# A fused decoder layer's engine orders and PSUM banks: from a slot table and a ring to written-out lists

**Profiler page.** How to read it: one execution, slowest core, us unless ns; L and a number is a source line. 1 busy time by engine, 2 the same in 40 slices (tenths; PEclk the granted TensorE clock), 3 DMA queues, 4 the chain that set the end, 5 groups by cost and what they waited for, 6 DMA issues and landing times.

```text
span 414.7 us, 6650 instructions
## 1 busy us (share of the span) xinstructions
PE 327.0 (79%) x2088; PEld 227.1 (55%) x2088; DVE 233.7 (56%) x808; ACT 171.7 (41%) x552; POOL 202.2 (49%) x274
## 2 busy tenths in 40 slices
PE   3767999799999869979778969594685734997970
PEld 2344655556865547757456847473563623554860
DVE  2235556744375776965766956756946730426243
ACT  1334477576267565347366246630232100342000
POOL 1114656666475554498856379840053061000774
PEclk9989999999999999998999998998899885999995
DMA  7999900010000000000000003233005005023453
GB/s 287 402 371 314 337 1 2 0 40 1 2 0 2 2 1 2 0 13 27 7 5 2 2 1 118 80 115 115 2 3 173 1 1 134 27 77 103 102 146 107
DMA packets 18182, 32.37 MB, mean 78 GB/s; under 512 B 4185, under 2 KB 12116, under 8 KB 17508
## 3 DMA queue, kind: packets, MB, share of 16 engines
q1 hardware_dynamic: 15652, 28.70, 20.1%
q0 software_dynamic: 2496, 3.25, 3.3%
HBM read 26.82 MB, written 8.84 MB: 86 GB/s over the span
## 4 chain that ended last, share of the span: by engine, by line
PE 33%; DVE 26%; POOL 14%; issue 11%; ACT 8%; DMA 6%; POOLq 1%; ACTq 0%; DVEq 0%; SPq 0%
PE psum L600 24%; PE psum L609 6%; POOL expert_rows L1639 4%; DMA region_b<-expert_out,slot_gather 3%; POOL region_t L1607 2%; POOL region_t L1606 2%; PE psum L710 2%; ACT region_t L1021 1%; ACT region_r L960 1%; POOL rstd L1594 1%; DVE bn_stats L1154 1%; DVE neg_max L1243 1%; ACT region_h L960 1%; DVE q_rope_tmp L1225 1%; DVE q_chunk L1230 1%
## 5 line engine op out<-in xcount | busy, mean ns | idle before, releaser
L1607 POOL TENSOR_SCALAR region_t<-region_t,prob_rsums 128x256 f32<-128x256 f32 x64 | 59.7, 932 | 0.0
L1606 POOL TENSOR_SCALAR region_t<-region_t,prob_rsums 128x128 f32<-128x128 f32 x64 | 41.6, 650 | 26.4 <-DVE prob_rsums L1237 26.1
L600 PE MATMUL psum<-region_c,region_h 128*128 128x512 f32 (+1 forms) x128 | 47.7, 620 | 2.6 <-issue 1.8
L1653 POOL DMA_INDIRECT region_b<-expert_out,slot_gather x20 | 20.2, 1012 | 45.9 <-DMA expert_out<-region_h 40.1
L1639 POOL DMA_INDIRECT expert_rows<-h_moe,slot_scatter x32 | 33.6, 1051 | 18.4 <-DVE slot_scatter L1485 11.4
L710 PE MATMUL psum<-region_h,region_b 128*128 128x256 f32 x128 | 39.6, 392 | 0.0
L1019 ACT ACTIVATE region_t<-psum,neg_max 128x128 f32<-128x128 f32 x64 | 24.0, 376 | 35.8 <-DVE neg_max L1243 35.8
L609 PE MATMUL psum<-consts,region_t 128*128 128x128 f32 x192 | 31.9, 276 | 0.0
L600 PE MATMUL psum<-w_folded_out,region_g 128*128 128x256 f32 (+1 forms) x136 | 31.6, 384 | 0.4 <-ACT region_g L960 0.4
L1021 ACT ACTIVATE region_t<-psum,neg_max 128x256 f32<-128x256 f32 x64 | 30.9, 482 | 0.0
L600 PE MATMUL psum<-region_t,region_h 128*64 128x256 f32 (+1 forms) x256 | 28.5, 344 | 0.5 <-ACT region_t L960 0.2
(11 more groups left out here) (212 smaller groups left out, 705.5 us busy)
## 6 DMA issues: line engine op xcount, KB each, us to landing
region_b<-in_expert_w_dram SPq DMA_DIRECT2D x10, 384.0 KB, 4.3
region_a<-in_fold_w_dram SPq DMA_DIRECT2D x3, 1152.0 KB, 9.9
region_a<-in_expert_w_dram SPq DMA_DIRECT2D x9, 384.0 KB, 10.5
expert_out<-region_h SPq DMA_DIRECT2D x8, 256.0 KB, 2.1
region_c<-in_expert_w_dram SPq DMA_DIRECT2D x5, 384.0 KB, 4.9
side_inputs<-in_expert_w_dram SPq DMA_DIRECT2D x4, 384.0 KB, 4.2
expert_rows<-region_g SPq DMA_DIRECT2D x10, 132.5 KB, 12.2
region_h<-expert_rows SPq DMA_DIRECT2D x5, 256.0 KB, 4.6
```

The lines of the kernel that those rows point to most:

```text
L600: return nc.tensor.matmul(out_, lhsT, rhs, start=first, stop=last)
L1606: g.tensor_scalar(pr[:, 0:P], pr[:, 0:P], rsum[:, hn, 0:1], None, ALU.mult)
L1607: g.tensor_scalar(pr[:, P:3 * P], pr[:, P:3 * P], rsum[:, hn, 1:2], None, ALU.mult).then_inc(sg["probs_normed"], 1)
L1653: g.indirect_dma_start(out=gbuf[:, n, :], out_offset=None, in_=y_dram, in_offset=bass.IndirectOffsetOnAxis(ap=gath[:, t, k:k + 1], axis=0) ...
```

**Starting point.**

- median of 3 runs: 417.63 us (417.37 to 417.95)
- the profiled execution's own time: 416.45 us
- its span: 414.7 us
- mean granted TensorE clock: 0.946
- TensorE matmul / VectorE / GpSimd / ScalarE busy: 327.0 / 233.7 / 202.2 / 171.7 us

**Computes.**

```python
# per batch b; h = layernorm(x)
fused = h @ w_kv_a                          # 256 x (192 + 64 + 64)
q  = rmsnorm(fused[:, :192]) @ w_qb         # 16 heads x (128 + 64), the 64 get rope
kv = rmsnorm(fused[:, 192:256]) @ w_kvb     # 16 heads x (128 + 128)
probs = softmax(causal(q_full @ k_full.T / sqrt(192)))
x += (probs @ v) @ w_o                      # attention, 16 heads
x += int8 SmoothQuant expert: gate_up = fside[b], down = ctx[b] on layernorm(x)
# then, over all batches: h = layernorm(x)
# router: sigmoid scores, 3 of 8 groups, 4 of 32 experts, 40 slots an expert
# x += sum of the chosen experts' silu(h Wg) * (h Wu) @ Wd, weighted,
#      + a shared expert of the same form
```

**Patch.** The plan, the slot table, the split into two orders and the ring are gone. Four text lists give each engine's steps, one word a step; the n-th word of a kind is the n-th step of that kind, so the order within a kind is kept, and different kinds stand in any order on each engine. In TensorE's list the digits behind a colon name the PSUM bank of each tile that the step fills. Semaphore counts follow from the lists. The statistics tile of the layer norms gets a second copy, and two waits are added for the new orders (ScalarE's first x_qscale behind the last latT on TensorE, VectorE's s_silu behind the s_mul before). The SyncE queue's list of transfers and every step's arithmetic stay.

```diff
-SLOT = ("scores", "exp", "*pv", "*q", 0, "rope", "probsT", "max", "norm", 1, "*probsT", "qT", "pv", 2, "q", 3, "*qT")
-SPLIT = ("q", "qT", "probsT", "pv", "hT", "fused", "latT", "prepM", "x_T", "x_back", "x_qT", "x_mm",
-         "x_back2", "x_qT2", "x_mm2", "r_T", "r_logit")
...
-FILL = (
-    ("x_stats", ("r_groups", 2)), ("x_norm", ("r_best", 2)), ("x_T", ("r_choose", 2)),
-    ("x_scale", ("s_gate", 0)), ("x_scale", ("s_up", 0)), ("x_scale", ("r_weights", 2)),
-    ("x_back", ("s_silu", 0)), ("x_back", ("s_mul", 0)), ("x_back", ("r_pos", 2)), ("x_qscale", ("s_down", 0)),
-    ("x_qscale", ("s_gate", 1)), ("x_qscale", ("r_slots", 2)), ("x_round", ("s_silu", 1)),
-    ("x_tanh", ("s_up", 1)), ("x_tanh", ("s_gate", 2)), ("x_smooth2", ("s_add", 0)), ("x_scale2", ("s_mul", 1)),
-    ("x_back2", ("s_down", 1)), ("x_round2", ("s_silu", 2)), ("x_round2", ("s_add", 1)), ("x_mm2", ("s_up", 2)),
-    ("r_norm", ("s_mul", 2)), ("r_logit", ("s_down", 2)), ("r_logit", ("s_gate", 3)), ("r_pos", ("s_up", 3)),
-    ("r_slots", ("s_add", 2)), ("r_slots", ("s_silu", 3)), ("r_slots", ("s_down", 3)),
...
-def plan():
-    places = [[] for _ in range(4 * NHU + 200)]
-    def place(at, step):
-        places[at].append(step)
-        if step[0] in SPLIT:
...
-    steps += [("attention",)]
-    for hn in range(NHU):
-        u = hn // 2 + ahead
-        for what in SLOT:
-            if what in (0, 1, 2, 3):
-                steps += places[4 * hn + what]
-            elif what in ("scores", "max"):
-                steps.append((what, hn))
...
-    scatters = [("scatter", b - 1, i) for i in range(NJ * TOPK)]
-    for kind, _ in CROSS_AND_ROUTE:
-        steps.append(late(kind, b))
-        n = SCATTER_AFTER.count(kind)
-        steps += scatters[:n]
-        scatters = scatters[n:]
-        steps += [step for after, step in FILL if after == kind and (step[0][0] == "s" or step in left)]
-        left = [step for step in left if (kind, step) not in FILL]
...
+CODES = {"s": "scores", "m": "max", "e": "exp", "n": "norm", "t": "probsT", "v": "pv", "q": "q", "r": "rope", "u": "qT"}
+TENSOR_ORDER = """
+setup hT:0 hT:1 fused:2 fused:3 prepM:45 latT:6 prepM:70 latT:1 q:24 u:3 u:5 attention prepM:67 prepM:43 s s q:56
+prepM:74 s s u:3 u:5 t:6 t:4 s s prepM:73 t:5 q:64 t:7 s s v t:3 u:5 u:6 t:4 hT:7 v hT:3 s prepM:56 prepM:73 s
+fused:4 t:5 q:67 s v t:3 t:4 s latT:5 u:6 u:7 t:3 fused:4 v s s t:5 v latT:6 t:7 hT:4 hT:3 q:56 s s q:74 t:3 u:5 u:6
+v t:7 s t:4 s u:5 u:6 t:3 v s q:74 s t:5 v t:6 s t:3 q:74 u:5 u:6 s v s t:3 t:7 s fused:4 y_first:5 u:6 s v u:3 t:7
+y_last t:4 s t:6 s y_first:3 fused:7 y_last v hT:5 t:4 s latT:6 hT:7 latT:3 s t:4 fused:5 v q:63 x_T:7 s fused:5 t:4
+s v t:6 latT:3 u:5 u:7 latT:4 x_back:57 s t:6 s q:34 x_qT:65 t:7 s x_mm:3 v t:4 u:6 u:5 t:7 s s q:36 x_back2:5 v t:7
...
+t:7 s t:3 v s s x_back2:5 t:4 v t:6 s t:7 x_qT2:34 v t:5 x_mm2:6 t:7 y_first:3 t:4 t:5 v y_first:6 r_T:7 v r_logit:4
+y_last y_last s_gate:5 s_up:7 tail s_gate:0 s_up:1 r_pos:2 x_T:4 s_gate:3 x_back:62 s_down:4 s_up:5 x_qT:70 s_down:6
+x_mm:4 s_down:2 x_back2:1 x_qT2:35 x_mm2:7 r_T:0 r_logit:6 r_pos:4 s_gate:2 s_up:1 s_down:3 xpT:5 xpT:7 gate_up:0
+gate_up:6 hidT:4 gate_up:2 xpT:1 xpT:3 xpT:5 down:7 hidT:0 gate_up:4 hidT:6 gate_up:1 down:2 down:5 hidT:3 gate_up:7
+hidT:0 gate_up:6 down:4 down:1 hidT:2 gate_up:5 hidT:3 down:0 down:7 hidT:6 down:4 mix:1 mix:2 mix:3
...
+"""
+VECTOR_ORDER = """
+setup ln1_stats ln1_norm latents prepM latents prepM ln1_stats r r ln1_norm prepM prepM m m n ln1_stats n ln1_stats
+r r prepM m m wx t n n m m n prepM n t r r m m t n n ln1_norm m prepM n prepM m t n latents r r m t m n n latents t
+m m ln1_norm n n r r m m n wx r r t n m t m n n m n r r t m m t n n r r m m n t m n n latents m n y_add t m m n n
...
+x_round t n n m x_mm m x_gate t m x_smooth2 m n n x_back2 n t x_round2 m n n t x_mm2 r_stats t r_norm r_groups
+r_best y_add y_add x_stats r_choose x_norm r_weights x_T r_slots x_smooth s_silu s_mul x_back s_silu s_add s_mul
+x_round s_silu s_mul s_add x_mm x_gate s_add x_smooth2 x_back2 x_round2 x_mm2 r_stats r_norm r_groups r_best
+r_choose r_weights r_slots s_silu s_mul s_add xpT gate_up slot_weights gate_up gate_up xpT gate_up gate_up onehot
+onehot onehot onehot onehot onehot onehot gate_up onehot onehot onehot onehot gate_up onehot onehot onehot onehot
+onehot gate_up combine mix combine mix combine combine mix combine
+"""
...
+"""
+GPSIMD_ORDER = """
...
+scatter n n scatter scatter x_gate n n n n n n n r_stats x_stats r_choose x_T scatter scatter scatter scatter
+scatter scatter scatter scatter x_gate r_stats r_choose scatter scatter scatter scatter scatter scatter scatter
+scatter gather gather gather gather gather
+"""
...
+def written(text, every_second={}):
+    taken, steps, banks = {}, [], {}
+    for word in text.split():
+        word, _, fills = word.partition(":")
+        kind = CODES.get(word, word)
+        n = taken.get(kind, 0)
+        step = steps_of(kind)[2 * n + every_second[kind] if kind in every_second else n]
+        taken[kind] = n + 1
+        steps.append(step)
+        banks[step] = [int(k) for k in fills]
+    return steps, banks
...
-    def __init__(self, steps):
+    def __init__(self, steps, banks):
         self.at = {}
-        filled, emptied, n = [0] * NBANK, [0] * NBANK, 0
-        ring = list(range(NBANK))
+        filled, emptied = [0] * NBANK, [0] * NBANK
         self.before_attention = None
         for step in steps:
             if step[0] == "attention":
                 self.before_attention = list(emptied)
-                ring = list(range(BANK_W, NBANK))
-            elif step[0] == "tail":
-                ring = list(range(NBANK))
+            items = [(name,) + step[1:] for name in ITEMS.get(step[0], ())]
             if step[0] == "q":
-                for j in range(NJ):
-                    k = ring[n % len(ring)]
-                    n += 1
-                    self.at[("q", NJ * step[1] + j, step[2])] = (k, emptied[k], filled[k] + 1, emptied[k] + 1)
-                    filled[k] += 1
-                    emptied[k] += 1
-            for name, empties in ITEMS.get(step[0], []):
-                k = ring[n % len(ring)]
-                n += 1
-                self.at[(name,) + step[1:]] = (k, emptied[k], filled[k] + 1, emptied[k] + empties)
+                items = [("q", NJ * step[1] + j, step[2]) for j in range(NJ)]
+            assert len(items) == len(banks[step])
+            for item, k in zip(items, banks[step]):
+                self.at[item] = (k, emptied[k], filled[k] + 1, emptied[k] + 1)
                 filled[k] += 1
-                emptied[k] += empties
+                emptied[k] += 1
 def decoder_layer(nc, x, w_kv_a, fold_w, rope_w, fside_t, ctx_t, small_w, expert_w, consts, out):
-    steps = plan()
-    steps_te, steps = tensor_steps(steps), other_steps(steps)
-    ring = Ring(steps_te)
+    order_pe, banks = written(TENSOR_ORDER)
+    order_act, _ = written(SCALAR_ORDER, {"probsT": 1 - PT_DVE, "pv": 1, "xpT": 0})
+    order_dve, _ = written(VECTOR_ORDER, {"probsT": PT_DVE, "xpT": 1})
+    order_pool, _ = written(GPSIMD_ORDER)
+    ring = Ring(order_pe, banks)
...
-        stats = sb("bn_stats", [P, 2, 6])
+        stats = sb("bn_stats", [P, 2, NJ, 6])
...
                 elif kind == "x_qscale":
                     b, = a
                     act.wait_ge(sg["inv_ready"], b + 1)
+                    if b == 0:
+                        wait_filled(act, ("latT", NT - 1))
                     if b >= 1:
                         act.wait_ge(sg["q2_ready"], b)
...
                     b, = a
                     dve.wait_ge(sg["shared_tanh"], b + 1)
+                    if b >= 1:
+                        wait_emptied(dve, ("su", b - 1))
                     empties(v.scalar_tensor_tensor(es[:, 1, :], es[:, 0, :], 1.0, bank(("sg", b)),
                                                    ALU.add, ALU.mult), ("sg", b))
```

More of the change, by code:

```diff
@@ L78 @@
 SLOTS_A, SLOTS_B, SLOTS_C = 9, 10, 5
[L83 to L88, removed]
@@ L95 @@
-SLOT = ("scores", "exp", "*pv", "*q", 0, "rope", "probsT", "max", "norm", 1, "*probsT", "qT", "pv", 2, "q", 3, "*qT")
-SPLIT = ("q", "qT", "probsT", "pv", "hT", "fused", "latT", "prepM", "x_T", "x_back", "x_qT", "x_mm",
-         "x_back2", "x_qT2", "x_mm2", "r_T", "r_logit")
-Y_AT, WX_AT, WX_FIRST = 19, 55, 43
-PREP_AT = (0, 1, 5, 7, 12, 16)
-FRONT_AT, FRONT_GAPS, FRONT_NEXT = (20, 40, 54), (0, 2, 5, 8), 4
-FILL = (
-    ("x_stats", ("r_groups", 2)), ("x_norm", ("r_best", 2)), ("x_T", ("r_choose", 2)),
-    ("x_scale", ("s_gate", 0)), ("x_scale", ("s_up", 0)), ("x_scale", ("r_weights", 2)),
-    ("x_back", ("s_silu", 0)), ("x_back", ("s_mul", 0)), ("x_back", ("r_pos", 2)), ("x_qscale", ("s_down", 0)),
-    ("x_qscale", ("s_gate", 1)), ("x_qscale", ("r_slots", 2)), ("x_round", ("s_silu", 1)),
-    ("x_tanh", ("s_up", 1)), ("x_tanh", ("s_gate", 2)), ("x_smooth2", ("s_add", 0)), ("x_scale2", ("s_mul", 1)),
```

(145 more changed lines are left out.)

**After the run.** Change in run time: -5.5%.

| | before | after |
|---|---|---|
| median | 417.79 us (417.37 to 418.00, 4 runs) | 395.06 us (393.27 to 396.25, 4 runs) |
| ratio to before | 1 | 0.9454 (0.9412 to 0.9496) |
| span of the profiled execution (its own time) | 414.7 us (416.45) | 394.1 us (396.25) |
| mean granted TensorE clock | 0.946 | 0.929 |
| TensorE matmul / VectorE / GpSimd / ScalarE busy | 327.0 / 233.7 / 202.2 / 171.7 us | 321.5 / 244.9 / 204.5 / 170.7 us |

The five windows of the earlier trace rows in the trace after: length, then busy us (instructions) of TensorE matmul, weight load, VectorE, ScalarE and GpSimd, granted clock, DMA share, GB/s.

A forecast was written before the change was run, and what follows sets the result against it. TensorE, working in program order, was taken to bound attention, and the last batch's cross and routing chain the part after it. 417.6 - 9 (attention) - 4 + 1 (behind it) = 405.6 us; predicted 406, range 396 to 418.

The forecast's parts named there:

- TensorE bounds attention, and no work is removed: Attention, about 32 to 284 us: TensorE in program order is the limit; the change moves work and wins only idle time.
- It stands before steps whose operand isn't there yet: Attention: TensorE waits for missing inputs while other heads' work could run; the cross block's scaled rows alone cost 9.4 us.
- The attention term: Attention: about 40% of TensorE's 22.5 us idle time from 60 to 260 us is won back, 9 us.
- Only TensorE's own order was weighed: Attention: the other engines, busy 20 to 31 us of each 40, were held not to be the bound.
- 4 us less 1 us behind attention: After attention: moving shared-expert matmuls out of the chain gains 4 us; the last residual addition behind group choice costs 1 us.
- The way to slower: All engines: early-placed steps hold up what follows; 0.12 us on each of 64 heads costs 7.7 us, to 425; chance 0.14.

The follow-up runs named there:

- the ring with all passing undone: Kernel after, with ScalarE's and GpSimd's shared steps in TensorE's and VectorE's order and attention's banks again taken in a ring: 404.03 us.
- passing undone with the named banks: Kernel after, with ScalarE's shared steps in TensorE's order and GpSimd's in VectorE's, banks unchanged: 407.19 us.

**Why the prediction was wrong in size, though right in direction.**

The main cause of the 22.7 us is that TensorE, which works through its list in order and limits attention, hardly waits there any more: its idle time in that stage fell from 30.8 to 11.3 us while its busy time stayed at 220 us, and attention's last addition ended 21.1 us earlier. About 9.7 us of the gain are GpSimd's: with its list alone put back in VectorE's order the kernel took 404.72 us instead of 395.06. 10 to 13 us are the places of the steps: with ScalarE and GpSimd put back in the order of TensorE and VectorE the kernel took 407.19 us with the named banks and 404.03 us with banks from a ring, against 417.25 before.

- **TensorE bounds attention, and no work is removed: right.** Matmul busy time in attention was 220.2 us before and 220.7 after.
- **It stands before steps whose operand isn't there yet: right.** Moving its side steps one entry earlier, with nothing else changed, took its idle time in attention from 11.3 to 36.9 us and the kernel to 427.04 us; the wait for the scaled rows of the cross block alone went from 1.1 to 7.4 us (8.1 before the change).
- **The attention term, 40% of 22.5 us, 9 us: the step that failed.** It measured 21.1 us by the end of the last residual addition, and 23.6 us by the end of TensorE's last projection (283.76 us before, 260.18 after). The base was too small: 22.5 us are the idle time from 60 to 260 us, but the stage runs from 33 to 284 and holds 30.8. The share was too small as well: 19.5 of 30.8 us went, 63%, and 12.3 of 22.5 from 60 to 260 us. The ground given for the low share was that the chain of one head, from scores to transposes, keeps its length. That length was not measured, but several heads and side steps are under way at once, and the chain didn't set the pace: TensorE's wait to begin new scores until the exponent has read their bank, 3.8 us before, fell to 1.1.
- **Only TensorE's own order was weighed: a step left out.** GpSimd was busy 157 of 251 us in attention and so taken to be no limit. But it holds one link of the side steps' chain, the rope addition of 0.7 us, and in VectorE's order that waits behind normalisations (one addition behind two, of 1.9 and 1.5 us, while TensorE stood 2.15 us). Letting it and the small side steps go first is the 9.7 us above; with ScalarE's list alone put back in TensorE's order the loss is 1.3 us, within the spread of the runs.
- **4 us less 1 us behind attention: wrong.** That part took 130.5 us before and 130.9 after, and up to the last scatter 59.4 and 58.9. The delay of 2.3 us before the turn of the rounded operand did shrink, to 0.06 us, but later steps took most of it back: from that turn to the last normalisation the chain got longer, 16.3 us before (303.51 to 319.78) and 18.2 after (279.48 to 297.69). About 1.1 us of this is filler, other work placed between the steps, that stands later: the product behind the turn had its operand at 281.15 us and began at 282.16, behind a shared-expert matmul. The other 0.9 us lie where TensorE ran at its lower clock, 0.61 us instead of 0.40 for the same turns of the second rounded operand. The residual addition behind the group choice cost 2.2 us, not 1: the projection ended at 260.18 us and the addition began at 262.40.
- **The way to slower: its mechanism is real, its sign here wrong.** A step placed too early does hold up all that follows, at 32 us for one entry each. The written lists place them late enough.
- **The range, 396 to 418 us,** was missed by 0.9 us, and the sum, 12 us of gain, was about half of what came. The attention term was 12 us short; that the 3 us counted behind attention didn't come hid a part of this, which is luck.

What stays open: places on TensorE's list and on VectorE's were not told apart, since lists of the two kernels don't fit together engine by engine. The 10 to 13 us of the places are what is left when the rest is undone; that exact places matter this much is shown from the other side, by the loss of 32 us. Nor is it settled why the ring with all passing undone (404.03 us, 403.37 to 407.54) is not slower than passing undone with the named banks (407.19 us, 405.84 to 410.05); the two ranges overlap.

**What to carry to other kernels.**

Take the idle time of the engine that limits a stage over the whole stage, and read in the list of waits whose operands it stands for: that time is what a new order can win, and here it won nearly two thirds. An engine that is busy 63% of the stage can still be what the limit waits for, when a short link of a side chain stands in its list behind longer work that nobody is waiting for; let the short link pass. Such an order is sharp: one entry too early on the limiting engine cost more than the whole reordering won, while the choice of buffers, once it permits the order, was worth nothing in attention.

**What the runs showed of the hardware that was not expected.**

Behind attention TensorE has less to do in the new order, 20.8 and 9.7 us busy in the two stretches up to the last scatter instead of 22.8 and 12.4, and its granted clock there is lower, 0.80 and 0.71 instead of 0.90 and 0.83. The four turns of the last normalised rows, which stand on the chain, took 0.66 us at the upper of its two levels (2.4 GHz) before, and 1.12 us after, at 1.2 GHz, behind 5.04 us without a matmul; before, the pause was 3.28 us. In all seven traces with the new order behind attention they took 1.11 or 1.12 us, behind 5.04 to 5.06 us without a matmul. The two before and after:

```profile
320.57 0.66 PE L609 MATMUL psum<-consts,h_moe 128*128 128x128 f32 x4 [3.28 <-DVE h_moe L1163]
```
```profile
298.48 1.12 PE L522 MATMUL psum<-consts,h_moe 128*128 128x128 f32 x4 [5.04 <-DVE h_moe L1079]
```

So filler taken off a chain of waits can cost a little of what it gives: routing up to the last scatter is 0.5 us longer (24.37 instead of 23.88), and these turns alone make 0.46 of it. The Trainium skill, page "TensorE: Matmul & The Clock Gate", Part 1, says that the throttled clock is the default and that activity releases it; the rows agree, with 1.12 against 0.66 us for the same turns.
